# GpSimd makes the low part of the tanh for the second half of the features

## The chip, the cores and the metric

The kernel runs on 8 cores of one Trainium2 chip. Each core takes 8 of the 64 batch rows and the whole of both recurrences; the cores don't talk to each other. The time is the device time of the slowest core, in microseconds (us).

## The reference

Two recurrences over 64 time steps, on x of shape (64, 64, 512) and a condition of shape (64, 512). The first is a GRU over x that starts from the condition; its states are added to x. The second takes that sum as the drive of a network of 512 FitzHugh-Nagumo units, integrated by one Runge-Kutta step of fourth order a time step; its states are added again.

```python
def _derivative(q, p, drive, coupling, bias):
    i_couple = jnp.tanh(q) @ coupling.T
    dq = q - q ** 3 / 3.0 - p + drive + i_couple + bias
    dp = EPSILON * (q + ALPHA - BETA * p)
    return (dq, dp)
...
    r = jax.nn.sigmoid(i_r + h_r)
    z = jax.nn.sigmoid(i_z + h_z)
    n = jnp.tanh(i_n + r * h_n)
    h_new = (1.0 - z) * n + z * h
...
x = x + _L0_cond_ref(cond_2048, x, L0_cond_W_ih, L0_cond_W_hh, L0_cond_b_ih, L0_cond_b_hh)
x = x + _L1_cond_ref(cond_2048, cond_2048, x, L1_cond_coupling, L1_cond_bias)
```

So each time step has four stages, one after the other: the tanh of the stage's q, its product with the coupling matrix, the sums that give the next q.

## The kernel before

Features lie on the partitions: 512 features are 4 blocks of 128, and a state is a tile of 128 partitions by 4 blocks by 8 batch rows, 32 columns in all. `HALVES` splits the blocks in two halves of 16 columns.

For float32 results from float16 products every operand is split in a high and a low part. `tanh(n)` on ScalarE (lines 446 and 447) does this for stage n, one half after the other: it writes the high part of the tanh as float16 into the tile `mov`, and the same tanh once more as float32 into `t32`. `low_tanh` (line 707) then subtracts the high part from `t32` and writes the low part into `mov`. In the kernel before VectorE does this for both halves, with `tl_done` as semaphore.

`stage(n)` on TensorE makes the product in 32 small matmuls with a weight load each (line 289): first 16 with the low weights (`cpl_lo`), which need the high part of the tanh only (`th_done`), then 16 with the high weights (`cpl_hi`), which need high and low part. Of these the first 4 read the first half of the features, the next 4 the second half, and so on for the second half of the results; the waits for the low part stand at the first and at the fifth. Each half of the results has its own signal (`cur_sum`).

VectorE then closes the stage. `add_low` makes `part` from the low columns of the result and `base`, `next_q` adds the high columns and gives the next q. `base` holds the linear terms and the cube, made from `square` and `cubic` while TensorE works. ScalarE waits for each half of the next q and makes its tanh.

The GRU of the next time step is laid between the stages: TensorE runs `candidate_sums`, `reset_sums` and `update_sums` (32 matmuls each, lines 263 and 265) behind the fourth, the first and the second stage of a time step. Behind the third stage it has none. In 24 of the time steps products of the late half of x with W_ih stand there (line 231): nine wide ones in 12 steps, three in the 12 others. TensorE's program is a loop over pairs of time steps; at its end `forget` lowers the semaphores again by what the pair has counted.

GpSimd has the sums that are in no hurry: `next_p`, `add_term`, `output`, the reset product and the candidate input of the GRU, `residual` (x plus the new h, into `x1`), which VectorE's `drive` waits for to make `E`. Its program is written out step by step in one order, as VectorE's is; an engine does its instructions in that order, and an instruction that waits holds up what stands behind it.

All operands stay on the chip. Transfers matter in the first 30 us only (weights and x on SP's queue), and eight stores of the output follow during the run.

Of the kernel before, what the change touches and what calls it, by code (L numbers as in the profile page):

```python
# [9 lines left out]
ALU = mybir.AluOpType  # L10
# [39 lines left out]
def gru_fhn(nc, x, cond, w_ih, w_hh, vecs_in, coupling, out):  # L50
# [27 lines left out]
    HALVES = ((0, KC // 2), (KC // 2, KC))  # L78
# [8 lines left out]
    HI, LO = slice(AT_HI, AT_HI + B), slice(AT_LO, AT_LO + B)  # L87
# [17 lines left out]
    with ctx:  # L105
# [9 lines left out]
        def sems(*names):  # L115
            return [sem(n) for n in names]
# [28 lines left out]
        mov = [sb("mov0", [P, KC, SLOT], F16), sb("mov1", [P, KC, SLOT], F16)]  # L145
        t32 = sb("t32", [P, KC, B])
# [28 lines left out]
        clip_done, E_done, w1_done, w1x2_done, w1d3_done, z_done, zs_done, zterm_done = sems(  # L175
            "clip_done", "E_done", "w1_done", "w1x2_done", "w1d3_done", "z_done", "zs_done", "zterm_done")
        lin_done = [sem(f"lin{s + 1}_done") for s in range(4)]
        lin_term_done, x_scaled_done = sems("lin_term_done", "x_scaled_done")
        x1_done, y_done, stored = sems("x1_done", "y_done", "stored")

        def flat(t):
# [43 lines left out]
        def _(pe):  # L225
# [56 lines left out]
            def stage(n, turned=0):  # L282

                banks, t = cur[(n + turned) % 2], mov[(n + turned) % 2]

                def product(wp, m, mh, k, cols, start=False):
                    i = m - HALVES[mh][0]
                    slot = banks[mh][:, i * SLOT:(i + 1) * SLOT]
                    return nc.tensor.matmul(slot[:, cols], wp[:, k, m * P:(m + 1) * P], t[:, k, cols],  # L289
                                            start=start, stop=False, skip_group_check=True)  # L290


                for kh, (k0, k1) in enumerate(HALVES):
                    pe.wait_ge(th_done, 2 * n + kh + 1)
                    for mh, (m0, m1) in enumerate(HALVES):
                        for m in range(m0, m1):
                            for k in range(k0, k1):
                                product(cpl[1], m, mh, k, WITH_LOW_WEIGHTS, start=m == m0 and k == 0)

                for mh, (m0, m1) in enumerate(HALVES):  # L300
                    for kh, (k0, k1) in enumerate(HALVES):
                        if mh == 0:
                            pe.wait_ge(tl_done, 2 * n + kh + 1)
                        for m in range(m0, m1):
                            for k in range(k0, k1):
                                last = product(cpl[0], m, mh, k, WITH_HIGH_WEIGHTS)
                    last.then_inc(cur_sum, 1)
# [40 lines left out]
            def forget(h_count, stages):  # L348

                if h_count:  # L350
                    pe.sem_inc(hlo_done, -h_count)
                pe.sem_inc(th_done, -2 * stages)
                pe.sem_inc(tl_done, -2 * stages)

# [171 lines left out]
        @block.gpsimd  # L528
        def _(pool):
            def tt(o, a, b, op):  # L530
                return nc.gpsimd.tensor_tensor(flat(o), flat(a), flat(b), op)  # L531

            def next_p(t, i, of):

                pool.wait_ge(zterm_done, 4 * t + i + 1)
                if i == 0:
                    tt(zs, zterm[0], q[0], ALU.add).then_inc(zs_done, 1)
                else:
                    pool.wait_ge(zs_done, 4 * t + i)
                    tt(zs, zs, zterm[of], ALU.add).then_inc(zs_done, 1)  # L540

            def residual(t):
                pool.wait_ge(h_done, t + 1)
                nc.gpsimd.tensor_tensor(x1[t % 2][:, :, :], x_cols(t), h[:, :, :], ALU.add).then_inc(x1_done, 1)

            def add_term(t, s, i):

                pool.wait_ge(lin_term_done, t * len(LIN_TERMS) + LIN_TERMS.index((s, i)) + 1)
                if i == 0:
                    tt(lin[s], (None, None, w1x2, w1d3)[s], lin_terms[s, 0], ALU.add).then_inc(lin_done[s], 1)  # L550
                else:
                    pool.wait_ge(lin_done[s], (s + 1) * t + i)
                    tt(lin[s], lin[s], lin_terms[s, i], ALU.add).then_inc(lin_done[s], 1)

            def split_late_input(k):

                if k > 0:
                    pool.wait_ge(x1lo_done, k)
                nc.gpsimd.tensor_scalar(x_scaled[:, :], xr[:, 1, k, :], X_SCALE, 1.0, ALU.mult, ALU.mult).then_inc(x_scaled_done, 1)
                pool.wait_ge(x_scaled_done, k + 1)  # L560
                nc.gpsimd.tensor_copy(xhi[:, 1, k, :], x_scaled[:, :]).then_inc(x1hi_done, 1)
                pool.wait_ge(x1hi_done, k + 1)
                nc.gpsimd.tensor_tensor(xlo[:, 1, k, :], x_scaled[:, :], xhi[:, 1, k, :], ALU.subtract).then_inc(x1lo_done, 1)

            def output(t):

                pool.wait_ge(clip_done, t + 2)
                pool.wait_ge(x1_done, t + 1)
                nc.gpsimd.tensor_tensor(y_cols(t), x1[t % 2][:, :, :], q[0][:, :, :], ALU.add).then_inc(y_done, 1)

            def reset_state(g):
                pool.wait_ge(r_done, g + 1)
                pool.wait_ge(hn1_done, g + 1)
                tt(rhn, r, hn1, ALU.mult).then_inc(rhn_done, 1)

            def candidate_input(g):
                pool.wait_ge(rhn_done, g + 1)
                pool.wait_ge(gi_done, 4 if g < HALF_T else 7 + MG)
                nc.gpsimd.tensor_tensor(npre[:, :, :], rhn[:, :, :], gate_cols(ROW_N, KC, g), ALU.add).then_inc(npre_done, 1)

            def state_less_candidate(g):
                pool.wait_ge(n_done, g + 1)
                tt(hmn, h, n_gate, ALU.subtract).then_inc(hmn_done, 1)


            pool.wait_ge(vec_in, 16)
            nc.gpsimd.tensor_scalar(drive_bias[:, :, :], vecs[:, 2 * MG:].unsqueeze(2).broadcast_to([P, KC, B]), -SHIFT, c,
                                    ALU.add, ALU.mult).then_inc(drive_bias_done, 1)
            nc.gpsimd.tensor_copy(hn_bias[:, :, :], vecs[:, MG + 2 * KC:2 * MG].unsqueeze(2).broadcast_to([P, KC, B])).then_inc(hn_bias_done, 1)
            pool.wait_ge(x0_in, 16)  # L590
            reset_state(0)
            candidate_input(0)
            state_less_candidate(0)
            residual(0)
            for t in range(T):
                more = t + 1 < T

                if t > 0:
                    output(t - 1)
                next_p(t, 0, 0)  # L600
                add_term(t, 2, 0)
                add_term(t, 3, 0)
                add_term(t, 2, 1)

                next_p(t, 1, 2)
                add_term(t, 3, 1)
                add_term(t, 3, 2)
                if more:
                    reset_state(t + 1)
                    candidate_input(t + 1)  # L610

                next_p(t, 2, 3)
                if more:
                    state_less_candidate(t + 1)

                    residual(t + 1)
                next_p(t, 3, 4)
                if t == 0:
                    pool.wait_ge(x1_in, 16)
                if t < KC:  # L620
                    split_late_input(t)
            output(T - 1)

        @block.vector
        def _(dve):
# [75 lines left out]
                    dve.wait_ge(lin_done[s], (s + 1) * t + i)  # L701
                    axpy(lin[s], q[i - 1], term(s, i), lin[s]).then_inc(lin_done[s], 1)

            def low_tanh(n, hf):
                k0, k1 = HALVES[hf]
                dve.wait_ge(t32_done, 2 * n + hf + 1)
                nc.vector.tensor_tensor(mov[n % 2][:, k0:k1, LO], t32[:, k0:k1, :], mov[n % 2][:, k0:k1, HI],  # L707
                                        ALU.subtract).then_inc(tl_done, 1)

# [97 lines left out]
            for t in range(T):  # L807
                more = t + 1 < T
                n = 4 * t

                if t > 0:
                    clip_q(t)
                low_tanh(n, 0)
                square(n)
                low_tanh(n, 1)
                cubic(n)
                add_base(t, 0)
                add_term(t, 1, 0)
# [4 lines left out]
                add_term(t, 1, 1)  # L823

                square(n + 1)
                low_tanh(n + 1, 0)
                cubic(n + 1)
                low_tanh(n + 1, 1)
                add_base(t, 1)
                if more:  # L830
                    if t + 1 == HALF_T:
# [10 lines left out]
                add_term(t, 2, 2)  # L842

                square(n + 2)
                low_tanh(n + 2, 0)
                cubic(n + 2)
                low_tanh(n + 2, 1)
                if t + 1 == STEPS:
                    dve.wait_ge(gi_done, 7)
                if more:  # L850
# [12 lines left out]
                if more:  # L863
                    new_h(t + 1)
                square(n + 3)
                low_tanh(n + 3, 0)
                cubic(n + 3)
                low_tanh(n + 3, 1)
                if t + 2 < T:
                    low_h(t + 2)  # L870
                add_base(t, 3)
# [45 lines left out]
```

## Time and profile before

| | |
|---|---|
| median of 3 runs | 463.12 us (462.75 to 464.53) |
| profiled execution, its own time | 462.28 us |
| its span on the slowest core (core 0) | 460.4 us |
| spans of the 8 cores | 457.9 to 460.4 us |
| mean granted clock of TensorE | 0.980 to 0.993 |
| time steps | 64, one in 6.47 us in the second half of the run |

The span goes from the first to the last instruction; the profiled execution's own time is 1.9 us longer. PE is TensorE's matmuls, PEld its weight loads, DVE VectorE, ACT ScalarE, POOL GpSimd. Busy shares are shares of the span. Times of single instructions are in us from the start of the span; a row of the timeline that ends in x16 stands for 16 instructions in a row, with the time from the first start to the last end. Most VectorE instructions have line 627, which is a helper, so they are told apart by what they write and read. The program's names for tiles have lost their numbers: `q` is the q of any stage, `t` is `t32`.

### The profile page before, as it was taken

Reading aid. Unit: us, or ns where it says so; the run is one execution under the profiler, and the core shown is the slowest. Engines: PE = TensorE matmul, PEld = TensorE weight load, DVE = VectorE, ACT = ScalarE, POOL = GpSimd, SP = SyncE. Lnnn points to the kernel's source line nnn. Section 1 sums busy time; section 2 is a strip of 40 time slices with the busy share of each in tenths; the row PEclk is TensorE's granted clock in tenths of the full one; section 3 lists DMA queues with packets and bytes.
Section 4 is the critical chain, followed back from the end, with each engine's and each line's share of the span. In section 5 each row is a group of like instructions: output and inputs, shape, how many; then the busy total and the mean of one; then the engine's idle time right before and its main releaser. Section 6 shows DMA issues by size and latency. Waiting matters only on the chain.

```text
span 460.4 us, 37349 instructions; the slowest of 8 cores (457.9 to 460.4 us)
## 1 busy us (share of the span) xinstructions
PE 409.7 (89%) x14672; PEld 397.2 (86%) x14672; DVE 430.3 (93%) x3429; ACT 294.7 (64%) x2043; POOL 221.5 (48%) x914
## 2 busy tenths in 40 slices
PE   0797898999999999999999889988898889988894
PEld 0697888999999999999998888988898888988894
DVE  2868999999999999999999999999999999999996
ACT  3786656666666666666666666666666666666663
POOL 0004665554455445544554555554554555555552
PEclk9998799999999999999999999999999999999996
DMA  6980000000000000000000000000000000000000
GB/s 150 327 258 4 6 6 0 6 14 1 2 1 13 1 1 1 1 14 1 1 1 17 2 1 1 1 14 1 1 1 12 1 1 1 1 14 1 1 1 14
DMA packets 5839, 10.27 MB, mean 22 GB/s; under 512 B 896, under 2 KB 1920, under 8 KB 5760
## 3 DMA queue, kind: packets, MB, share of 16 engines
q1 hardware_dynamic: 5760, 9.47, 6.9%
q14 instruction: 60, 0.49, 0.3%
q8 instruction: 19, 0.31, 0.3%
HBM read 8.42 MB, written 1.05 MB: 21 GB/s over the span
## 4 chain that ended last, share of the span: by engine, by line
PE 79%; DVE 7%; ACT 4%; SPq 3%; issue 3%; DMA 3%; POOL 0%; POOLq 0%; DVEq 0%
PE cur L289 45%; PE rn_b L265 11%; PE rn_b L263 11%; PE z_b L265 6%; PE z_b L263 5%; SPq L215 3%; ACT mov L446 3%; PE x_b L231 3%; DMA whh_raw<-in_w_hh 3%; DVE part L627 2%; DVE q L627 2%; DVE lin L627 1%; DVE mov L707 1%; ACT gi L406 0%; DVE w L627 0%
## 5 line engine op out<-in xcount | busy, mean ns | idle before, releaser
L289 PE MATMUL cur<-mov,cpl_lo 128*128 128x32 f16 x4096 | 143.1, 177 | 31.9 <-ACT mov L446 30.5
L289 PEld LDWEIGHTS cur<-mov,cpl_lo 128*128 128x128 f16 x4096 | 122.4, 96 | 39.9 <-ACT mov L446 37.9
L289 PE MATMUL cur<-mov,cpl_hi 128*128 128x32 f16 x4096 | 146.5, 177 | 1.2 <-DVE mov L707 1.2
L289 PEld LDWEIGHTS cur<-mov,cpl_hi 128*128 128x128 f16 x4096 | 125.2, 96 | 2.0 <-DVE mov L707 1.7
L263 PE MATMUL rn_b<-hmov,whh_lo 128*128 128x32 f16 x2048 | 118.5, 177 | 0.0
L265 PE MATMUL rn_b<-hmov,whh_hi 128*128 128x32 f16 x2048 | 118.5, 176 | 0.0
L446 ACT ACTIVATE mov<-q 128x16 f16<-128x16 f32 x384 | 79.6, 207 | 52.2 <-DVE q L627 52.2
L263 PEld LDWEIGHTS rn_b<-hmov,whh_lo 128*128 128x128 f16 x2048 | 108.4, 96 | 0.0
L265 PEld LDWEIGHTS rn_b<-hmov,whh_hi 128*128 128x128 f16 x2048 | 108.2, 95 | 0.0
L707 DVE TENSOR_TENSOR mov<-t,mov 128x16 f16<-128x16 f32 x512 | 91.2, 178 | 5.7
L627 DVE SCALAR_TENSOR_TENSOR part<-cur,base 128x16 f32<-128x16 f32 x512 | 86.4, 174 | 4.0 <-PE cur L289 1.0
L531 POOL TENSOR_TENSOR zs<-zs,zterm 128x32 f32<-128x32 f32 x192 | 48.3, 252 | 65.1 <-ACT zterm L395 65.0
L447 ACT ACTIVATE t<-q 128x16 f32<-128x16 f32 x384 | 76.6, 199 | 0.0
L263 PE MATMUL z_b<-hmov,whh_lo 128*128 128x32 f16 x1024 | 59.6, 177 | 0.6 <-issue 0.6
L446 ACT ACTIVATE mov<-qraw 128x16 f16<-128x16 f32 x128 | 26.6, 208 | 51.7 <-DVE qraw L627 51.7
L265 PE MATMUL z_b<-hmov,whh_hi 128*128 128x32 f16 x1024 | 59.6, 177 | 0.0
L627 DVE SCALAR_TENSOR_TENSOR q<-cur,part 128x16 f32<-128x16 f32 x384 | 58.8, 169 | 0.0
L263 PEld LDWEIGHTS z_b<-hmov,whh_lo 128*128 128x128 f16 x1024 | 54.4, 96 | 0.7 <-issue 0.7
L265 PEld LDWEIGHTS z_b<-hmov,whh_hi 128*128 128x128 f16 x1024 | 54.3, 96 | 0.0
L531 POOL TENSOR_TENSOR lin<-lin,lin_term 128x32 f32<-128x32 f32 x192 | 47.9, 250 | 9.7 <-DVE hn L627 0.4
L627 DVE SCALAR_TENSOR_TENSOR v<-sq,q 128x32 f32<-128x32 f32 x256 | 51.3, 200 | 0.0
L721 DVE TENSOR_TENSOR sq<-q 128x32 f32<-128x32 f32 x256 | 50.8, 198 | 0.0
(80 smaller groups left out, 808.2 us busy)
## 6 DMA issues: line engine op xcount, KB each, us to landing
wih_raw<-in_w_ih SPq DMA_DIRECT2D x12, 256.0 KB, 8.5
whh_raw<-in_w_hh SPq DMA_DIRECT2D x12, 256.0 KB, 9.7
xr<-in_x SPq DMA_DIRECT2D x2, 512.0 KB, 9.8
cpl_raw<-in_coupling SPq DMA_DIRECT2D x4, 256.0 KB, 11.8
out<-y SPq DMA_DIRECT2D x8, 128.0 KB, 2.1
vecs<-in_vecs SPq DMA_DIRECT2D x1, 14.0 KB, 2.1
h<-in_cond SPq DMA_DIRECT2D x1, 16.0 KB, 6.9
```

What stands on the lines that cost most here:

```text
L215: sp.dma_start(to[:, k, gate_features(gate)], source[k * P:(k + 1) * P, gate_features(gate)]).then_inc(arrived[gate][k], 16)
L231: last = nc.tensor.matmul(out_cols, wp, xp, start=start and k == e == 0, stop=False, skip_group_check=True)
L263: nc.tensor.matmul(slot[:, WITH_LOW_WEIGHTS], whh[1][:, k, m * P:(m + 1) * P], hmov[:, k, WITH_LOW_WEIGHTS], start=first and i == k == 0, ...
L265: last = nc.tensor.matmul(slot[:, WITH_HIGH_WEIGHTS], whh[0][:, k, m * P:(m + 1) * P], hmov[:, k, WITH_HIGH_WEIGHTS], start=False, stop=Fa ...
L289: return nc.tensor.matmul(slot[:, cols], wp[:, k, m * P:(m + 1) * P], t[:, k, cols], start=start, stop=False, skip_group_check=True)
L446: nc.scalar.activation(mov[n % 2][:, k0:k1, HI], src[:, k0:k1, :], ACT.Tanh).then_inc(th_done, 1)
L447: nc.scalar.activation(t32[:, k0:k1, :], src[:, k0:k1, :], ACT.Tanh).then_inc(t32_done, 1)
L531: return nc.gpsimd.tensor_tensor(flat(o), flat(a), flat(b), op)
L627: return nc.vector.scalar_tensor_tensor(out=o, in0=a, scalar=k, in1=b, op0=op0, op1=op1)
L707: nc.vector.tensor_tensor(mov[n % 2][:, k0:k1, LO], t32[:, k0:k1, :], mov[n % 2][:, k0:k1, HI], ALU.subtract).then_inc(tl_done, 1)
L721: nc.vector.tensor_tensor(flat(sq), flat(q[s]), flat(q[s]), ALU.mult).then_inc(sq_done, 1)
```

## The change

The low part of the second half moves to GpSimd in every stage, with a semaphore of its own, `tl1_done`. VectorE keeps the first half. In GpSimd's program the new instruction stands first in the part of each of the first three stages of a time step, so `output` and `next_p` follow it there; in the fourth stage `residual` follows it. TensorE waits for `tl_done` at the first product with high weights and for `tl1_done` at the fifth, and lowers both at the end of a pair of time steps.

```diff
-                            pe.wait_ge(tl_done, 2 * n + kh + 1)
+                            pe.wait_ge((tl_done, tl1_done)[kh], n + 1)
...
-                pe.sem_inc(tl_done, -2 * stages)
+                pe.sem_inc(tl_done, -stages)
+                pe.sem_inc(tl1_done, -stages)
...
+            def low_tanh(n):
+                k0, k1 = HALVES[1]
+                pool.wait_ge(t32_done, 2 * n + 2)
+                nc.gpsimd.tensor_tensor(mov[n % 2][:, k0:k1, LO], t32[:, k0:k1, :], mov[n % 2][:, k0:k1, HI],
+                                        ALU.subtract).then_inc(tl1_done, 1)
+
...
+                low_tanh(4 * t)
                 if t > 0:
                     output(t - 1)
                 next_p(t, 0, 0)
...
+                low_tanh(4 * t + 1)
                 next_p(t, 1, 2)
...
+                low_tanh(4 * t + 2)
                 next_p(t, 2, 3)
                 if more:
                     state_less_candidate(t + 1)
-
+                low_tanh(4 * t + 3)
+                if more:
                     residual(t + 1)
                 next_p(t, 3, 4)
...
-            def low_tanh(n, hf):
-                k0, k1 = HALVES[hf]
-                dve.wait_ge(t32_done, 2 * n + hf + 1)
+            def low_tanh(n):
+
+                k0, k1 = HALVES[0]
+                dve.wait_ge(t32_done, 2 * n + 1)
...
-                low_tanh(n, 0)
+                low_tanh(n)
                 square(n)
-                low_tanh(n, 1)
                 cubic(n)
...
                 square(n + 1)
-                low_tanh(n + 1, 0)
+                low_tanh(n + 1)
                 cubic(n + 1)
-                low_tanh(n + 1, 1)
                 add_base(t, 1)
```

The third and the fourth stage of VectorE's program change as the second does.

## Rows read from the trace of the kernel before

**Rows 1.** The page: busy us, share of the span, instructions of each engine.

```profile
PE 409.7 (89%) x14672; PEld 397.2 (86%) x14672; DVE 430.3 (93%) x3429; ACT 294.7 (64%) x2043; POOL 221.5 (48%) x914
```

**Rows 2.** The page: the chain that ended last, shares of the span by engine.

```profile
PE 79%; DVE 7%; ACT 4%; SPq 3%; issue 3%; DMA 3%; POOL 0%; POOLq 0%; DVEq 0%
```

**Rows 3.** The timeline of TensorE's weight loads: start, length, what, [idle before, releaser].

```profile
255.47 0.48 PEld L289 LDWEIGHTS cur<-mov,cpl_lo 128*128 128x128 f16 x16 [0.70 <-ACT mov L446]
255.88 0.52 PEld L289 LDWEIGHTS cur<-mov,cpl_hi 128*128 128x128 f16 x16
...
257.54 0.50 PEld L289 LDWEIGHTS cur<-mov,cpl_hi 128*128 128x128 f16 x16
...
259.17 0.47 PEld L289 LDWEIGHTS cur<-mov,cpl_hi 128*128 128x128 f16 x16
...
260.77 0.47 PEld L289 LDWEIGHTS cur<-mov,cpl_hi 128*128 128x128 f16 x16
```

**Rows 4.** The timeline of ScalarE over the same four stages.

```profile
255.21 0.22 ACT L446 ACTIVATE mov<-q 128x16 f16<-128x16 f32 x1 [0.21 <-DVE q L627]
...
255.54 0.20 ACT L447 ACTIVATE t<-q 128x16 f32<-128x16 f32 x1
...
255.77 0.21 ACT L395 ACTIVATE zterm<-q 128x32 f32<-128x32 f32 x1
...
257.17 0.20 ACT L447 ACTIVATE t<-qraw 128x16 f32<-128x16 f32 x1
...
258.80 0.20 ACT L447 ACTIVATE t<-q 128x16 f32<-128x16 f32 x1
...
260.40 0.20 ACT L447 ACTIVATE t<-q 128x16 f32<-128x16 f32 x1
```

**Rows 5.** The timeline of VectorE over the same four stages.

```profile
255.65 0.25 DVE L627 SCALAR_TENSOR_TENSOR v<-sq,q 128x32 f32<-128x32 f32 x1
255.82 0.16 DVE L707 TENSOR_TENSOR mov<-t,mov 128x16 f16<-128x16 f32 x1
...
256.11 0.24 DVE L627 SCALAR_TENSOR_TENSOR E<-x,drive_bias 128x32 f32<-128x32 f32 x1
256.35 0.17 DVE L627 SCALAR_TENSOR_TENSOR part<-cur,base 128x16 f32<-128x16 f32 x1
...
257.45 0.16 DVE L707 TENSOR_TENSOR mov<-t,mov 128x16 f16<-128x16 f32 x1
257.56 0.19 DVE L627 SCALAR_TENSOR_TENSOR v<-sq,q 128x32 f32<-128x32 f32 x1
...
259.03 0.18 DVE L707 TENSOR_TENSOR mov<-t,mov 128x16 f16<-128x16 f32 x1
...
260.64 0.17 DVE L707 TENSOR_TENSOR mov<-t,mov 128x16 f16<-128x16 f32 x1
```

**Rows 6.** The timeline of GpSimd over the first three of these stages.

```profile
255.58 0.27 POOL L544 TENSOR_TENSOR x<-xr,h 128x32 f32<-128x32 f32 x1 [0.79 <-DVE h L680]
256.06 0.25 POOL L531 TENSOR_TENSOR zs<-zs,zterm 128x32 f32<-128x32 f32 x1 [0.20 <-ACT zterm L395]
...
258.16 0.25 POOL L531 TENSOR_TENSOR lin<-w1d,lin_term 128x32 f32<-128x32 f32 x1
258.37 0.25 POOL L531 TENSOR_TENSOR lin<-lin,lin_term 128x32 f32<-128x32 f32 x1
```

**Rows 7.** GpSimd's groups by form: busy us, mean ns | idle before.

```profile
L531 POOL TENSOR_TENSOR zs<-zs,zterm 128x32 f32<-128x32 f32 x192 | 48.3, 252 | 65.1 <-ACT zterm L395 65.0
...
L563 POOL TENSOR_TENSOR xlo<-x_scaled,xhi 128x256 f16<-128x256 f32 x4 | 2.7, 670 | 0.3
```

**Rows 8.** The chain in order of time, a step with nine late products.

```profile
90.47 0.99 PE x_b L231 x9
```

**Rows 9.** Two stretches of core 3: busy us of each engine, PEclk, DMA.

```profile
254.00:261.00 7.00, 6.08 (x226) 5.99 (x227) 6.82 (x58) 4.47 (x34) 3.39 (x14) 0.76 0.01 2
261.00:268.00 7.00, 6.40 (x245) 6.30 (x245) 6.87 (x59) 4.62 (x36) 3.63 (x15) 1.00 0.00 1
```

More of the change, by code:

```diff
@@ L177, in gru_fhn @@
         lin_done = [sem(f"lin{s + 1}_done") for s in range(4)]
-        lin_term_done, x_scaled_done = sems("lin_term_done", "x_scaled_done")
+        lin_term_done, x_scaled_done, tl1_done = sems("lin_term_done", "x_scaled_done", "tl1_done")
         x1_done, y_done, stored = sems("x1_done", "y_done", "stored")
@@ L844, in _ @@
                 square(n + 2)
-                low_tanh(n + 2, 0)
+                low_tanh(n + 2)
                 cubic(n + 2)
-                low_tanh(n + 2, 1)
                 if t + 1 == STEPS:
@@ L865, in _ @@
                 square(n + 3)
-                low_tanh(n + 3, 0)
+                low_tanh(n + 3)
                 cubic(n + 3)
-                low_tanh(n + 3, 1)
                 if t + 2 < T:
```

## Prediction

> **What bounds the kernel now.** I read the page first, for the busy shares [rows 1] and the chain that ended last [rows 2]. VectorE is the busiest engine, 93%, but the chain runs through TensorE for 79% of the span and through VectorE for 7%. So busy time alone doesn't say what a lighter VectorE is worth. The rest was read from one step in the middle of the run, engine by engine: TensorE's weight loads [rows 3], ScalarE [rows 4], VectorE [rows 5], GpSimd [rows 6]. The rows hold the fourth stage of one step (loads from 255.47) and the first three of the next (257.13, 258.76, 260.37). From one fourth stage to the next is one step, 6.47 us; there are 64.
>
> Each stage has 16 products with low weights and 16 with high weights. A load lasts 0.10 us, and 16 that follow one another without a wait take 0.47 [rows 3], so they start (0.47 - 0.10)/15 = 0.025 apart. The high group of the second and of the third stage takes just 0.47: no wait. That of the first takes 0.50 and that of the fourth 0.52, so 0.03 and 0.05 of waiting are in them. The one real hole is 0.70 ahead of the fourth stage, where no product of the other recurrence is left to fill the time.
>
> The fifth load of a high group is the one that waits for the low part of the tanh of the second half. It starts 0.10 after the group's first load plus the wait: 257.67, 259.27, 260.87 and, in the fourth stage, 256.04 (255.88 + 0.10 + 0.05, with rounding). VectorE ends that low part at 257.61, 259.21, 260.81 and 255.98 [rows 5]. Each load starts 0.06 later, which is about what a semaphore takes to reach TensorE: ScalarE's high tanh ends at 255.43 [rows 4] and its load starts at 255.47 [rows 3]. So in all four stages the instruction that the change moves lies on the path or within 0.01 us of it. This is the row that decides the case.
>
> **The change part by part.**
>
> *VectorE loses 256 instructions.* Each lasts 0.16 to 0.18 and takes a place of some 0.10 in the queue (257.45, next start 257.56). I put the gain at nothing. The place lies between the square and the cubic term, and the cubic term waits for the square anyway; the partial sums that close a stage wait for the last products of TensorE, which are not earlier. What hides the gain is TensorE; without that cover it would be 256 x 0.10 = 26 us (a rival below).
>
> *GpSimd gains 256.* Three terms make its path: start, length, and the way back.
> Start: ScalarE's scaled term ends at 255.98 [rows 4] and GpSimd, idle and waiting for it alone, starts at 256.06 [rows 6]: 0.08. VectorE starts 0.03 to 0.04 behind ScalarE's copy in the second and third stage; in the other two it takes 0.08 as well, since its queue was not free [rows 4, 5].
> Length: no row has 16 columns on GpSimd. The same operation with 32 columns has a mean of 252 ns, with 256 columns 670 [rows 7]: 1.87 ns a column, so 222 ns for 16. From below, if all of the 252 shrank with the columns, 126; from above, if none did and it met the disturbance of the longest short row, 0.27 [rows 6]. I take 0.22, since the two rows are of the same kind of operation and leave little to choose.
> Way back: between 0.04 and 0.08 by the two semaphore times above; I take the 0.06 that VectorE's own low part needs.
>
> The ScalarE copy of the tanh that it reads ends at 255.74, 257.37, 259.00 and 260.60 [rows 4]. Adding 0.08 + 0.22 + 0.06 = 0.36 the fifth load can start at 256.10, 257.73, 259.36 and 260.96, against 256.04, 257.67, 259.27 and 260.87 now. TensorE is late by 0.06 in the fourth stage, 0.06 in the first, 0.09 in the second and 0.09 in the third: 0.30 a step. Nothing takes it back: the sums of a stage, the next state, the next tanh and the products that fill the time between stages all follow those loads, and shift with them.
>
> *Work moved on GpSimd.* In the fourth stage the residual now stands behind the low part. It starts at 255.58 today [rows 6]. It will start when the low part (255.82, to 256.04) lets it: short operations follow each other 0.04 before the end of the last (258.16 + 0.25 = 258.41, next start 258.37), so at 256.00, ending at 256.27. VectorE's scaled drive E waits for it, so 256.31 in place of 256.11 [rows 5]; E is drawn out by GpSimd's next operation as it is today (0.24), so the partial sum behind it in VectorE's queue starts some 0.17 later (as behind the drawn-out v: 255.65, then 255.82), at 256.48 against 256.35. Of these 0.13 TensorE's own delay covers 0.06, which leaves 0.07; whatever is spare ahead of the next stage's first load comes off that. I take the middle, 0.04 a step, between 0 and 0.07.
> In the other stages the moved operations (output, state update, linear terms, reset product, candidate input) start up to 0.2 later; their readers come later still, so I cost them at nothing. If a reset product were in the way, the fourth stage would show it through the new h.
>
> *TensorE's waits and decrements.* The number of waits stays. One more semaphore is lowered at each of the 32 turns of the loops. No row shows its price. All of the sequencer's work there (three decrements and a branch) fits today in the hole of 0.70, so a quarter of it, 0.18, is the most, and 0 the least. In steps with an empty hole I cost it at 0; where late input products stand in the hole too (11 steps) at the middle, 0.09.
>
> *The sum.* In 12 steps nine wide products of the late input rows stand in the hole. They take 0.99 [rows 8], more than the hole, so the fourth stage has time to spare there and only the other three stages count: 0.24. In 11 steps three such products and the turn of the loop stand there: 0.24 + 0.09 = 0.33. In the other 41: 0.34.
> 41 x 0.34 + 12 x 0.24 + 11 x 0.33 = 13.9 + 2.9 + 3.6 = 20.4 us. The profiled execution took 462.3, so 482.7; the median of the runs shown is 0.8 above that execution, so I say 483, 4.3% slower.
>
> **Bounds.** With 0.17 for the length (halfway to the lower end) each stage gains 0.05: about 0.10 a step, 470. With 0.27 each loses 0.05 more: 0.20 x 64 = 13 us, 495.
>
> **Rivals.**
> *GpSimd is as fast as VectorE here* (its op takes the lower end, 0.126). Then the path is 0.08 + 0.13 + 0.06 = 0.27, each load starts where it does today, and only the decrements are left: 462.3 + 1 to 3, 463 to 465. For it speaks only that no row has this size; against it, the weak growth from 32 to 256 columns.
> *VectorE's queue is the bound.* Its place is the partial sum that closes each stage: if that waited for VectorE's queue and not for TensorE's products, the 0.10 given back in each stage would shorten each stage: 462 - 26 = 437. It decides from the point at which the gain in a step (0.40) passes TensorE's delay (0.34). For it: 93% busy. Against it: the 7% of the chain.
> *The two engines block each other.* v of the fourth stage starts 0.07 after GpSimd's residual and lasts 0.25, v of the first stage 0.19 with no GpSimd operation just begun [rows 5, 6]: 0.06 for a start close behind. With the new operation this falls on v in the first stage and on the base in the second, and in my sum it is hidden, as the sums behind them wait for TensorE. If the block lasted as long as GpSimd's operation, v would lose 0.10 more and the base of the second stage 0.17, of which 0.08 would pass TensorE's delay: 0.18 x 64 = 11.5 us, 494. The Trainium skill, SBUF — State Buffer, section Who interferes with whom, says that a VectorE instruction with two SBUF inputs and a GpSimd one that reads SBUF lock each other out for the whole instruction; this trace agrees that they disturb each other, with 0.06 and not the whole 0.27.
> *TensorE's clock falls.* On another core the granted clock had a mean of 0.76 in one 7 us stretch of this loop, and 226 loads ran where the next stretch at 1.00 had 245 [rows 9]: 19 x 0.025 = 0.48 us lost. A TensorE that waits more may be granted less. Were all of the remaining 390 us like that: 56 x 0.48 = 27 us, 510.
>
> **Chances.** The forecast 0.73; blocked engines 0.10; clock 0.05; some other loss 0.02; GpSimd as fast 0.06; VectorE's queue 0.04. So slower 0.90, same 0.06, faster 0.04, with 0.5% (2.3 us) as about what a measurement of this kernel can tell from no change. The range runs from the lower bound to past the blocked engines: 470 to 496, which leaves out the clock, the two rivals that aren't slower, and the rest.
>
> **What would show it.** The fifth load of each high group late by 0.06 to 0.09, so that these 16 loads take some 0.56 instead of 0.47 to 0.52; GpSimd's low part starting 0.08 after ScalarE's copy and lasting 0.22; the residual 0.4 later against the fourth stage's tanh; a step of about 6.81 in place of 6.47, and VectorE's busy share down with no gain. Wrong would be: a GpSimd operation of 0.13, or stages that close before TensorE's last products.

## Result and profile after

The changed kernel takes 481.67 us (median of 4 runs, 481.05 to 482.14); the kernel before took 463.73 beside it. The ratio is 1.0396, 95% interval 1.0377 to 1.0415: slower by 4%, where the forecast was 483. The profiled execution took 481.61, 19.3 more than that of before (462.28). Its spans are 476.9 to 479.8 on the eight cores, the granted clock of TensorE 0.965 to 0.986.

The page of the changed kernel, with the lines that answer to [rows 1] and [rows 2]:

```profile
PE 425.7 (89%) x14672; PEld 409.1 (85%) x14672; DVE 419.8 (87%) x3173; ACT 293.7 (61%) x2043; POOL 261.0 (54%) x1170
...
PE 47%; POOL 22%; issue 19%; DVE 4%; SPq 3%; DMA 3%; ACT 2%; POOLq 1%; DVEq 0%
```

VectorE lost 256 instructions and 6 points of busy share, and nothing came of it. GpSimd, which had no part in the chain, now has 22% of it, at a busy share of only 54%. The chain shows that GpSimd is on the path, not what that costs: the moved instruction itself has 4% of the span in it, the rest is other GpSimd work that the view follows back, and the 19% of issue is time for which it names no engine.

The timeline of TensorE's loads on the slowest core, from the fourth stage of one step to the fourth of the next, against [rows 3]:

```profile
292.12 0.48 PEld L289 LDWEIGHTS cur<-mov,cpl_lo 128*128 128x128 f16 x16 [0.70 <-ACT mov L447]
292.52 0.58 PEld L289 LDWEIGHTS cur<-mov,cpl_hi 128*128 128x128 f16 x16
...
294.24 0.57 PEld L289 LDWEIGHTS cur<-mov,cpl_hi 128*128 128x128 f16 x16
...
295.95 0.55 PEld L289 LDWEIGHTS cur<-mov,cpl_hi 128*128 128x128 f16 x16
...
297.63 0.55 PEld L289 LDWEIGHTS cur<-mov,cpl_hi 128*128 128x128 f16 x16
298.87 0.47 PEld L289 LDWEIGHTS cur<-mov,cpl_lo 128*128 128x128 f16 x16 [0.70 <-ACT mov L447]
```

The four high groups take 0.58, 0.57, 0.55 and 0.55, against 0.52, 0.50, 0.47 and 0.47: 0.06 + 0.07 + 0.08 + 0.08 = 0.29. The step is 298.87 - 292.12 = 6.75, against 6.47: 0.28 more. So nearly the whole growth of a plain step (one without late products) sits inside the high groups, at their fifth load. The hole of 0.70 ahead of the fourth stage is unchanged.

What the fifth load waits for: ScalarE's copies [rows 4] and GpSimd [rows 6] in the timeline of the same stages.

```profile
292.18 0.20 ACT L448 ACTIVATE t<-q 128x16 f32<-128x16 f32 x1
...
293.90 0.20 ACT L448 ACTIVATE t<-qraw 128x16 f32<-128x16 f32 x1
...
295.58 0.20 ACT L448 ACTIVATE t<-q 128x16 f32<-128x16 f32 x1
...
297.26 0.20 ACT L448 ACTIVATE t<-q 128x16 f32<-128x16 f32 x1
```

```profile
292.46 0.22 POOL L559 TENSOR_TENSOR mov<-t,mov 128x16 f16<-128x16 f32 x1 [1.04 <-ACT t L448]
292.64 0.30 POOL L545 TENSOR_TENSOR x<-xr,h 128x32 f32<-128x32 f32 x1
...
294.18 0.22 POOL L559 TENSOR_TENSOR mov<-t,mov 128x16 f16<-128x16 f32 x1 [1.02 <-ACT t L448]
...
295.86 0.22 POOL L559 TENSOR_TENSOR mov<-t,mov 128x16 f16<-128x16 f32 x1 [0.41 <-ACT t L448]
...
297.54 0.22 POOL L559 TENSOR_TENSOR mov<-t,mov 128x16 f16<-128x16 f32 x1
```

GpSimd starts 0.08 behind the end of the copy in all four stages (in the fourth 292.38, then 292.46) and lasts 0.22. In the fourth stage it ends at 292.68; the fifth load starts at 292.52 + 0.10 + (0.58 - 0.47) = 292.73, 0.05 later. Over the run, the groups by form have the same length, from the row that the forecast lacked in [rows 7]:

```profile
L559 POOL TENSOR_TENSOR mov<-t,mov 128x16 f16<-128x16 f32 x256 | 56.2, 220 | 163.5 <-ACT t L448 157.3
```

The residual `x` starts at 292.64. VectorE's E comes right behind it, in the timeline that answers to [rows 5]:

```profile
292.30 0.18 DVE L638 SCALAR_TENSOR_TENSOR v<-sq,q 128x32 f32<-128x32 f32 x1
...
292.98 0.23 DVE L638 SCALAR_TENSOR_TENSOR E<-x,drive_bias 128x32 f32<-128x32 f32 x1
293.13 0.16 DVE L638 SCALAR_TENSOR_TENSOR part<-cur,base 128x16 f32<-128x16 f32 x1
```

The residual ends at 292.94 and E starts at 292.98. Against the first load of the stage, E comes 0.86 behind it (0.64 before) and the partial sum 1.01 (0.88 before). v is no longer drawn out (0.18 against 0.25), since the residual has left its side.

Two more rows, of the waits of VectorE (total us, how often, longest), tell where the freed time went: the first before, the second after.

```profile
DVE part L627 <- PE cur L289: 1.0, 4, 0.3
```

```profile
DVE part L638 <- PE cur L289: 15.4, 68, 0.4
```

VectorE now stands at the partial sums, waiting for TensorE.

One thing in the 19.3 us was in no step of the forecast. A step is measured here from one clip of q (`clip_q`, once a time step) to the next. The median of the last 32 steps is 6.470 before and 6.743 to 6.758 on the eight cores after; of the steps ahead of them, those with nine late products went from 6.625 to 6.82, those with three and the turn of the loop from 6.535 to 6.89. But five of the last 32 steps are 0.15 to 0.40 longer than the median, and they are the same five on all eight cores: 1.2 us together (before, on the slowest core, one step, 0.10). The first half of the run has three more, the same on all cores, which add 0.5. In one, VectorE stands still where nothing is due. Its timeline there, and in a plain step two steps later:

```profile
274.11 0.30 DVE L638 SCALAR_TENSOR_TENSOR part<-cur,base 128x16 f32<-128x16 f32 x2
274.53 0.26 DVE L638 SCALAR_TENSOR_TENSOR q<-cur,part 128x16 f32<-128x16 f32 x2
...
288.07 0.31 DVE L638 SCALAR_TENSOR_TENSOR part<-cur,base 128x16 f32<-128x16 f32 x2
288.30 0.29 DVE L638 SCALAR_TENSOR_TENSOR q<-cur,part 128x16 f32<-128x16 f32 x2
```

q starts 0.42 behind the partial sums instead of 0.23, and no other engine is named for it. Experiment 12 comes back to this.

### The profile page after: what moved, and what is told of

It reads as the page before. It is cut to its first block, busy times and chain, and to the rows that moved or that the text cites. A ratio compares the mean times of both kernels' runs of the same rounds, so it can differ in the third digit from the quotient of the medians.

```text
span 479.8 us, 37381 instructions; the slowest of 8 cores (476.9 to 479.8 us)
## 1 busy us (share of the span) xinstructions
PE 425.7 (89%) x14672; PEld 409.1 (85%) x14672; DVE 419.8 (87%) x3173; ACT 293.7 (61%) x2043; POOL 261.0 (54%) x1170
## 4 chain that ended last, share of the span: by engine, by line
PE 47%; POOL 22%; issue 19%; DVE 4%; SPq 3%; DMA 3%; ACT 2%; POOLq 1%; DVEq 0%
PE cur L289 27%; PE rn_b L265 6%; PE rn_b L263 6%; POOL zs L532 5%; POOL lin L532 5%; POOL mov L559 4%; PE z_b L263 3%; PE z_b L265 3%; SPq L215 3%; DMA whh_raw<-in_w_hh 3%; POOL rhn L532 2%; POOL x L545 2%; POOL npre L586 2%; ACT mov L447 2%; PE x_b L231 1%
## 5 line engine op out<-in xcount | busy, mean ns | idle before, releaser
L289 PE MATMUL cur<-mov,cpl_hi 128*128 128x32 f16 x4096 | 161.1, 178 | 1.6 <-DVE mov L719 1.0
L559 POOL TENSOR_TENSOR mov<-t,mov 128x16 f16<-128x16 f32 x256 | 56.2, 220 | 163.5 <-ACT t L448 157.3
L289 PEld LDWEIGHTS cur<-mov,cpl_hi 128*128 128x128 f16 x4096 | 136.0, 96 | 6.3 <-DVE mov L719 1.4
L719 DVE TENSOR_TENSOR mov<-t,mov 128x16 f16<-128x16 f32 x256 | 47.1, 184 | 5.1
L638 DVE SCALAR_TENSOR_TENSOR v<-sq,q 128x32 f32<-128x32 f32 x256 | 48.7, 190 | 2.2
```

The lines of the kernel that those rows point to most:

```text
L559: nc.gpsimd.tensor_tensor(mov[n % 2][:, k0:k1, LO], t32[:, k0:k1, :], mov[n % 2][:, k0:k1, HI], ALU.subtract).then_inc(tl1_done, 1)
L638: return nc.vector.scalar_tensor_tensor(out=o, in0=a, scalar=k, in1=b, op0=op0, op1=op1)
```

## Experiments

All were timed beside the kernel before in five rounds; a ratio is against it. "Step" is the median of the last 32 steps, 6.47 before; "the long steps" are those that stand out above it.

**1. GpSimd's instruction without its path.** The kernel before, with an additional GpSimd instruction that nobody waits for.

```diff
+                nc.gpsimd.tensor_tensor(spare[n % 2][:, k0:k1, LO], hn_bias[:, k0:k1, :], xhi[:, 0, k0:k1, 0:B],
+                                        ALU.subtract).then_inc(tl1_done, 1)
```

> The kernel before, in which GpSimd makes, besides, one more operation of the same form (16 columns, a float32 and a float16 input, a float16 output in the same kind of places) at the four points of a time step where the changed kernel has it, waiting for the same ScalarE copy of the tanh; it reads constants and writes a tile that nobody reads, and VectorE still makes both low parts. Nobody waits for it. Theory of the path (TensorE waits for a later answer): the time stays near the one before, with only the later residual of the fourth stage to pay, 0.02 to 0.04 us in some 41 steps: 463 to 466 us. Rival (the load of GpSimd itself costs, by holding up VectorE and the other GpSimd work): most of the 18 us stays, 475 or more.

Measured: 467.16, ratio 1.0080 (1.0064 to 1.0096), step 6.558. So GpSimd's occupation is about a fifth of the loss of 18 us; the rest is the path through it. Yet the time is 3.7 above the kernel before, and 1.2 above the range of that theory. One part is the residual, which stands behind the new instruction here too:

```profile
277.95 0.30 POOL L545 TENSOR_TENSOR x<-xr,h 128x32 f32<-128x32 f32 x1
```

```profile
278.29 0.23 DVE L638 SCALAR_TENSOR_TENSOR E<-x,drive_bias 128x32 f32<-128x32 f32 x1
278.44 0.16 DVE L638 SCALAR_TENSOR_TENSOR part<-cur,base 128x16 f32<-128x16 f32 x1
```

It ends at 278.25 and E starts at 278.29; the first load of the next stage waits 0.09, where it did not wait before, while the fifth load of the fourth stage comes 0.04 sooner. The fifth loads of the second and third stage wait 0.02 and 0.03, where none waited; VectorE operations that start close behind the added GpSimd ones are longer, which would do it.

**2. A second semaphore.** The kernel before, VectorE making both halves with a semaphore each.

```diff
-                pe.sem_inc(tl_done, -2 * stages)
+                pe.sem_inc(tl_done, -stages)
+                pe.sem_inc(tl1_done, -stages)
```

> The kernel before with a second semaphore for the second half's low part, which VectorE still makes: only TensorE's wait and its further decrement at the turn of the loop differ. Theory: in the after trace the hole ahead of the fourth stage grew by 0.15 us in the 11 steps in which late products and the turn of the loop stand there, and not elsewhere: 11 x 0.15 = 1.7 us, 464 to 466 us. Rival: each of the 32 turns pays 0.15: 4.8 us, 468. Rival: it is hidden everywhere: 463.5.

Measured: 465.08, ratio 1.0033 (1.0020 to 1.0046). Only the steps with three late products and the turn of the loop changed, from 6.535 to 6.68. The hole ahead of the fourth stage in the same such step, in the timeline of the loads, before and here:

```profile
203.21 0.48 PEld L289 LDWEIGHTS cur<-mov,cpl_lo 128*128 128x128 f16 x16 [0.66 <-ACT mov L446]
```

```profile
204.68 0.48 PEld L289 LDWEIGHTS cur<-mov,cpl_lo 128*128 128x128 f16 x16 [0.80 <-ACT mov L447]
```

0.145 in 11 steps is 1.6 us, the whole difference. With an empty hole the second semaphore costs nothing, as assumed.

**3. The residual first.** The changed kernel, with two instructions of GpSimd exchanged.

```diff
-                low_tanh(4 * t + 3)
                 if more:
                     residual(t + 1)
+                low_tanh(4 * t + 3)
```

> The changed kernel with one difference: in the fourth stage GpSimd makes the residual first and the low part after it. The residual is ready 0.24 us before the ScalarE copy of the tanh, so it should not hold up the low part. Theory: what the later residual costs (0.02 to 0.04 us in some 41 steps, hidden elsewhere) comes back: 480 to 481 us. Rival (the residual then blocks VectorE's cubic term again, or itself delays the low part): 482 or more. Rival (the later residual was most of the loss): under 475.

Measured: 478.95, ratio 1.0340 (1.0318 to 1.0362), step 6.708. 0.04 a step comes back, 2.7 us in all, more than the 1 to 2 expected: the first four steps alone give 1.1. This is better than the changed kernel and far from the one before.

**4 and 5. Two stages each.** GpSimd makes the second half in the second and third stage only, and in the first and fourth only. The calls on GpSimd in 4 (in 5 they are `low_tanh(4 * t)` and `low_tanh(4 * t + 3)`); the others stay with VectorE:

```diff
+                low_tanh(4 * t + 1)
...
+                low_tanh(4 * t + 2)
...
-                low_tanh(n + 1, 1)
...
-                low_tanh(n + 2, 1)
```

> GpSimd makes the second half's low part in the second and third stage only, VectorE in the first and fourth; the residual stands where it stood before. Theory of the path: 0.08 us in each of these two stages, 0.16 x 64 = 10.2 us, and 1.7 for the decrement: 475 us. Rival (the loss comes from the order of GpSimd's work in the fourth stage and what it holds up in the first): no more than 466.

> GpSimd makes it in the first and fourth stage only, VectorE in the second and third. Theory of the path: 0.05 in the first and 0.05 in the fourth, and 0.04 more a step from the later residual, none of the fourth stage's in the 23 steps with late products: about 7 us and 1.7 for the decrement: 472 us. With the other run it should add up to the changed kernel: 475 + 472 - 465 = 482. Rival (the loss is one of the middle stages alone): 466 or less.

Measured: 476.01, ratio 1.0263 (1.0244 to 1.0281), step 6.615; and 474.94, ratio 1.0251 (1.0235 to 1.0267), step 6.61. The steps add up: 0.145 + 0.14 = 0.285, and with all four stages 0.28. In steps with nine late products they add to 0.145 + 0.045 = 0.19 (0.195 with all four): the fourth stage counts little there. The times do not add, since each of the two kernels pays for the second semaphore and has long steps of its own. The second is 3 above its expectation; its long steps, again the same on all cores, hold 2.0 of it in the last 32 steps.

**6. No low part for the second half.** VectorE's second `low_tanh` and TensorE's wait at the fifth load are left out, so that half of the tanh is float16 only; ScalarE still makes its copy, into a tile that nobody reads.

```diff
-                        if mh == 0:
-                            pe.wait_ge(tl_done, 2 * n + kh + 1)
+                        if mh == 0 and kh == 0:
+                            pe.wait_ge(tl_done, n + 1)
...
-                low_tanh(n, 1)
```

> The kernel before with the second half's low part left out (those columns stay zero, so the coupling product has that half of the tanh in float16 only); ScalarE still makes its copy, VectorE loses the 256 instructions as in the changed kernel, TensorE does not wait for them. It measures what the place in VectorE's queue is worth. Theory of the path: TensorE gains only its waits of 0.03 in the first and 0.06 in the fourth stage, some 4 us: 458 to 461 us. Rival (VectorE's queue is the bound): 256 x 0.10 = 26 us, 437 to 442.

Measured: 459.36, ratio 0.9922 (0.9903 to 0.9941), step 6.394. With VectorE freed and the wait gone, 3.8 us is the gain, although long steps take 1.4 to 1.7 us of the last 32 here too. VectorE's queue as the bound (437) is out. The steps with three late products and the turn of the loop fell to 6.395, as short as a plain one, although as many semaphores are lowered there as before (one of them by half as much, and each stage has one wait fewer). So the count of decrements alone does not set the price of the turn; what else does was not tested.

**7. The other half to GpSimd.** GpSimd makes the first half, whose copy is ready 0.21 sooner while its first load comes only 0.10 sooner; VectorE makes the second.

```diff
+                k0, k1 = HALVES[0]
+                pool.wait_ge(t32_done, 2 * n + 1)
```

> The same instruction on GpSimd, but for the first half of the features, whose low part TensorE needs at the first product with high weights; VectorE makes the second half. Two semaphores as in the changed kernel; in the third stage GpSimd makes it between the reset product and the candidate input. Before, the first half is ready 0.09 to 0.12 us before TensorE wants it, and GpSimd is 0.09 later: theory of the path: nothing lost on the first half, TensorE's waits for the second half shrink (VectorE's queue is shorter), so about 3 us below the two-semaphore kernel's 465: 460 to 464 us. Rival (the operation is dear on GpSimd wherever it stands): 475 or more.

Measured: 469.26, ratio 1.0141 (1.0117 to 1.0165), step 6.557: a miss. The waits inside the first three stages did go, but the fourth stage paid. In the third stage GpSimd's instruction stood ahead of the candidate input `npre`. Timeline of GpSimd and of VectorE, here:

```profile
275.98 0.25 POOL L559 TENSOR_TENSOR mov<-t,mov 128x16 f16<-128x16 f32 x1 [0.21 <-ACT t L448]
276.19 0.25 POOL L586 TENSOR_TENSOR npre<-rhn,gi 128x32 f32<-128x32 f32 x1
...
276.78 0.30 POOL L532 TENSOR_TENSOR hmn<-h,n_gate 128x32 f32<-128x32 f32 x1
```

```profile
276.99 0.16 DVE L639 SCALAR_TENSOR_TENSOR q<-cur,part 128x16 f32<-128x16 f32 x1
277.19 0.19 DVE L686 TENSOR_TENSOR zd<-zg,hmn 128x32 f32<-128x32 f32 x1
277.30 0.17 DVE L639 SCALAR_TENSOR_TENSOR q<-cur,part 128x16 f32<-128x16 f32 x1
```

and before:

```profile
260.34 0.25 POOL L579 TENSOR_TENSOR npre<-rhn,gi 128x32 f32<-128x32 f32 x1
```

```profile
261.48 0.17 DVE L627 SCALAR_TENSOR_TENSOR q<-cur,part 128x16 f32<-128x16 f32 x1
261.56 0.18 DVE L674 TENSOR_TENSOR zd<-zg,hmn 128x32 f32<-128x32 f32 x1
261.65 0.17 DVE L627 SCALAR_TENSOR_TENSOR q<-cur,part 128x16 f32<-128x16 f32 x1
```

`npre` leads to the candidate, to `hmn` (ends 277.08) and to `zd`, which stands in VectorE's queue between the two halves of q. The halves are 0.31 apart instead of 0.17, so the second half's tanh is late.

**8. The third stage left out of it.** As 7, with both halves on VectorE in the third stage.

```diff
-                low_tanh(4 * t + 2)
...
+                low_tanh(n + 2, 0)
```

> As the kernel in which GpSimd makes the first half (469.3 us), but in the third stage VectorE makes both halves as before, so that nothing stands ahead of the candidate input on GpSimd. Theory: that kernel lost its time because the candidate input, and behind it the candidate, h minus the candidate and VectorE's keep term, came late and held up the second half of the third stage's next q by 0.1 us. With that gone the second half's high tanh is in time again, the step falls from 6.56 to about 6.48, and what stays is the price of the second semaphore (1.6 us) and a little disturbance: 464 to 466. Rival: the loss comes from the disturbance of VectorE by the extra GpSimd operations in the first, second and fourth stage; then the time stays at 468 to 470 and the second half's high tanh stays late by 0.1.

Measured: 466.07, ratio 1.0073 (1.0060 to 1.0086), step 6.42. The theory held: the 0.14 a step is gone, and a plain step is even 0.05 shorter than before. The time is not below the kernel before, for the long steps hold 2.7 us of the last 32 steps, and the second semaphore costs its 1.6.

**9. Order.** The kernel before, with GpSimd's `output` moved behind an `add_term` and, in VectorE's fourth stage, the second low part ahead of the cubic term.

```diff
-                if t > 0:
-                    output(t - 1)
+                pool.wait_ge(clip_done, t + 1)
                 next_p(t, 0, 0)
                 add_term(t, 2, 0)
                 add_term(t, 3, 0)
                 add_term(t, 2, 1)
+                if t > 0:
+                    output(t - 1)
...
-                cubic(n + 3)
                 low_tanh(n + 3, 1)
+                cubic(n + 3)
```

> The kernel before with its order changed in two places and no work moved between engines: GpSimd makes the output sum behind the linear terms, so that VectorE's square in the first stage does not start behind it; VectorE makes the second half's low part ahead of the cubic term in the fourth stage. Theory: both let the second half's low part reach TensorE earlier: 0.03 in the first stage, 0.05 in the fourth where no late products stand: 3 to 4 us, 459 to 461 us. Rival (the cubic term and the base, then later, hold up the partial sum): 463 or more.

Measured: 471.97, ratio 1.0194 (1.0172 to 1.0215), step 6.646: a miss on the wrong side. So each edit was run alone.

**10. The exchange on VectorE alone**, the last three lines of that diff.

> The kernel before with one exchange: in the fourth stage VectorE makes the low part of the second half ahead of the cubic term. One of the two edits of the kernel that came out at 472.0 us. Theory: this edit does what it was meant for, the wait of the fourth stage's fifth load falls from 0.06 to 0.02, and the loss of 472 came from the other edit: 460 to 462. Rival: the cubic term comes later by 0.1, with it the base, E and the partial sum that closes the stage, and the next stage's first load is late by 0.05 to 0.08 a step: 465 to 468.

Measured: 465.75, ratio 1.0063 (1.0050 to 1.0077), step 6.546: as the rival had it. VectorE's timeline:

```profile
276.61 0.18 DVE L627 SCALAR_TENSOR_TENSOR v<-sq,q 128x32 f32<-128x32 f32 x1
...
276.83 0.27 DVE L627 SCALAR_TENSOR_TENSOR base<-v,lin 128x32 f32<-128x32 f32 x1
277.03 0.18 DVE L627 SCALAR_TENSOR_TENSOR E<-x,drive_bias 128x32 f32<-128x32 f32 x1
277.21 0.17 DVE L627 SCALAR_TENSOR_TENSOR part<-cur,base 128x16 f32<-128x16 f32 x1
```

The fourth stage's loads begin at 276.23, so the partial sum comes 0.98 behind them, 0.88 before [rows 3, 5]. The fifth load comes 0.04 sooner, but behind it the next stage's first load waits 0.08 and its fifth 0.03 longer.

**11. The moved output alone**, the lines ahead of them.

> The kernel before with the other edit of the kernel that came out at 472.0 us alone: GpSimd's output operation stands behind the term of the third stage's linear sum, where it runs beside VectorE's square and linear term of the second stage. Theory: it draws these out and makes the second and third stage's tanh parts wait, by about 0.1 a step: 468 to 471. Rival: moved work on GpSimd that nobody waits for costs nothing, and the loss came from the exchange on VectorE: 462 to 465.

Measured: 469.04, ratio 1.0132 (1.0117 to 1.0148), step 6.58: as the theory had it. GpSimd's `y` starts at 283.38 for 0.25. VectorE beside it, here and before:

```profile
283.19 0.28 DVE L628 SCALAR_TENSOR_TENSOR lin<-q,lin 128x32 f32<-128x32 f32 x1
283.39 0.28 DVE L722 TENSOR_TENSOR sq<-q 128x32 f32<-128x32 f32 x1
```

```profile
258.48 0.19 DVE L627 SCALAR_TENSOR_TENSOR lin<-q,lin 128x32 f32<-128x32 f32 x1
258.60 0.19 DVE L721 TENSOR_TENSOR sq<-q 128x32 f32<-128x32 f32 x1
```

Both are 0.09 longer, the low parts behind them are late, and the fifth loads of the second and third stage wait 0.05 more. The ratios of 10 and 11 add up to that of 9: 0.0063 + 0.0132 = 0.0195.

**12. VectorE's places filled again.** The changed kernel, with an instruction that nobody reads in the four places that VectorE had lost.

```diff
+            def pad(n):
+                k0, k1 = HALVES[1]
+                dve.wait_ge(t32_done, 2 * n + 2)
+                nc.vector.tensor_tensor(spare[n % 2][:, k0:k1, LO], hn_bias[:, k0:k1, :], xhi[:, 0, k0:k1, 0:B],
+                                        ALU.subtract).then_inc(pad_done, 1)
```

> The changed kernel, in which VectorE gets an instruction back in each of the four places that the change emptied: the same operation on constant inputs, into a tile that nobody reads, with the wait for the second half of the scaled tanh that stood there. It asks two things. First, what VectorE's freed places were worth: by the forecast nothing, so the step's median stays at 6.75 us; if they were worth 0.1 a stage the step grows by up to 0.4 and the time to about 505. Second, where the odd long steps come from (five of the last 32 steps are 0.15 to 0.40 longer, the same ones on all eight cores, 1.2 us together): they stand in each kernel that has fewer VectorE instructions and not in those that have as many as before. If a VectorE program with places taken out is their condition, they go away and the time falls to 480 to 481; if they belong to GpSimd's additional instructions, they stay and the time is 481.5 to 483.

Measured: 479.83, ratio 1.0354 (1.0338 to 1.0369), 1.8 below the changed kernel although it does more, and just under the 480 to 481 of the first answer. The step is 6.743 to 6.758 on the eight cores, as without: the freed places are worth nothing. Of the five long steps one is left (0.21 above the median, a late low part on GpSimd). What the last 32 steps hold above their median was 1.2 to 1.6 on the eight cores and is 0.2 to 0.6.

The traces say where the long steps come from. Count all the instructions that the trace has of VectorE, waits included: 64 a time step in the kernel before and here, 60 in the changed kernel. Every 128th of them is a place where VectorE can stand still for up to 0.35 us, as here in another long step of the changed kernel:

```profile
346.82 0.19 DVE L638 SCALAR_TENSOR_TENSOR hmov<-h,hmov 128x32 f16<-128x32 f32 x1
347.25 0.19 DVE L638 SCALAR_TENSOR_TENSOR base<-v,lin 128x32 f32<-128x32 f32 x1 [0.24 <-issue]
```

With 64 a step the 128th is the same instruction in every second step, the first stage's square, and 0.01 is lost there. With 60 it moves on by 8 places in every two steps (2 x 60 = 128 - 8) and passes the sums that close a stage. In the seven kernels with fewer than 64, 322 of the 325 halts of over 0.18 us, on all cores in the second half of the run, stand at such a place. Some 0.67 us behind each, a transfer of 8 KB starts on queue 14, which the page calls `instruction`. So the halts go with the place in VectorE's program, not with GpSimd's additional work; that they are the fetching of that program is read from the name of the queue, and no run varied it.

## Why the forecast came out

The mechanism was right and carries the result: the fifth load of each stage waits for GpSimd, and TensorE takes nothing back. Experiments 1 and 6 show that it is in the main this path and not GpSimd's occupation or VectorE's queue. By its steps:

- *Start and length*: 0.08 and 0.22 as forecast, to 0.01. The straight line through the two rows of [rows 7] held at 16 columns.
- *Way back*: 0.05 for 0.06. With that, the waits grew by 0.05 (fourth), 0.05 (first, without the residual), 0.08 and 0.08, forecast 0.06, 0.06, 0.09 and 0.09. Loads behind a wait also follow each other a little closer. So TensorE is late by 6.708 - 6.470 = 0.24 a step (experiment 3, which has no late residual), not by 0.30: this is the term that was mis-sized, by 0.06.
- *Residual*: 0.04 a step forecast, 0.04 measured (experiment 3). The partial sum behind it came 0.13 later, as worked out.
- *Second semaphore*: 0.09 in 11 steps forecast, 0.145 measured (experiment 2), nothing elsewhere. The forecast priced it by the number of decrements, which experiment 6 does not bear out.
- *VectorE's freed places*: nothing forecast, nothing measured (experiment 12). The place lay between the square and the cubic term in the first stage only; in the other three it stood behind the cubic term. That TensorE hides it holds for all four. What the freed places did change is where every 128th instruction of VectorE falls, and that was not in the forecast.
- *The sum*: 41 plain steps by 0.28 is 11.5, 12 by 0.195 is 2.3, 11 by 0.355 is 3.9: 17.7 against the 20.4 of the forecast. The profiled executions differ by 19.3. The 1.6 that remain are about what the long steps hold, 1.2 in the second half of the run and 0.5 in the first. So the forecast's small distance from the result owes something to chance: its terms were 2.7 too large, and a loss that it did not know made up for over half.
- *Blocked engines*, the rival of 494: operations of the two engines do draw each other out, as experiments 1 and 11 show, and where VectorE's path has no room this costs 0.02 to 0.1 a stage. In the changed kernel it lies behind TensorE's own lateness, as the sum assumed. The Trainium skill, SBUF — State Buffer, section Who interferes with whom, says that such a pair of instructions, VectorE's with two SBUF inputs and GpSimd's reading SBUF, lock each other out for a whole instruction; the square in experiment 11 started 0.01 behind a GpSimd operation of 0.25 and was 0.09 longer, so the trace agrees that one holds up the other, but the measured price is about a third of a whole instruction.
- *TensorE's clock*, the rival of 510: it did show stretches such as this one (busy us of the engines, PEclk, DMA share and GB/s, core 6), more often than before (core 6 has a mean of 0.965, 0.983 before):

```profile
266.00:273.00 7.00, 6.40 (x239) 6.26 (x236) 6.36 (x53) 4.29 (x33) 3.98 (x18) 0.77 0.00 0
```

  The step that starts in it, at 266.17, took 6.82: 0.06 above the median. Before, on the same core, the step that starts at 256.23 stood 0.18 above its median; the granted clock was 0.80 from 252 to 259. So a TensorE that waits for GpSimd at each stage loses less by a lower clock, and this rival is out.

## What to carry over

Before moving work from the busiest engine to an idle one, look for who waits for the instruction: here the fifth load of each stage started 0.06 behind it, so most of the 0.06 to 0.09 us by which GpSimd ended later went through four times a step, while the freed engine only waited elsewhere. Cost such a move as start, length and way back against the copy that it reads, and count what stands behind it in the new engine's order; the moved residual cost 0.04 a step and, in experiment 7, the candidate input 0.14. If an instruction must go to the slower engine, give it the half with time to spare, and keep it out of the places where another chain passes; that made the plain step shorter than before (experiment 8), though no kernel with the work on GpSimd had a shorter time than the kernel before. And where an engine's program loses or gains instructions, look whether a few steps grow by 0.1 to 0.4 on all cores alike.

## What the runs showed of the hardware

- One more semaphore to lower on TensorE at the turn of the loop cost 0.145 where three late products stand in the hole too, and nothing where it is empty (experiment 2). The count is not all of it: with as many as before, experiment 6 lost the whole excess of such a step (6.538 before, 6.395 there).
- A VectorE operation that starts with or just behind a GpSimd operation is up to 0.09 longer (0.28 against 0.19, experiment 11), also when both are short. It can fall on the other side: in the changed kernel's fourth stage `base` starts at 292.65, 0.01 behind the residual, and keeps 0.18, while the residual lasts 0.30 (0.27 before).
- VectorE can stand still at every 128th of its instructions (waits counted), for 0.20 to 0.32 at six places in the last 32 steps of the changed kernel, and what that costs depends on the instruction that falls there: on core 0 the halt of 0.20 ahead of the update gate's sum (317.52) lengthens no step, the one of 0.24 ahead of the clip of `z` (462.11) its step by 0.25. All seven kernels in which that place wanders (the changed one and experiments 3 to 8) hold 1.2 to 3.1 us above the median in their last 32 steps (one core of experiment 8 only 0.6); those in which it stays hold at most 0.7, experiment 12 among them.
